# Plain scores issued four places earlier in a fused attention and FFN kernel

## The edit

Plain score n + 36 (and n + 37) now stands beside turned score n instead of n + 4: the loop issues plain scores from the first step on (n = 0 to 27) and no longer in the eighth (n = 28 to 31). The wide ring of six banks starts at 28 instead of 32. On VectorE the output work of group 0 (`outputs1(b, 0)`) comes after maximum 55 instead of 51, and the low part of the turned maxima (`max_low`) of groups 1 and 2 after maxima 42 and 58 instead of 38 and 54. One transpose of the next batch takes another bank.

```diff
@@ -41,7 +41,7 @@
-WIDE_FROM = 4 * NH - LEAD + GH
+WIDE_FROM = 4 * NH - LEAD
@@ -88,7 +88,7 @@
-PLACED = {"xt": (2, 6), ...
+PLACED = {"xt": (2, 5), ...
@@ -1262,12 +1262,12 @@
                             n = 4 * GH * g + GH * k + 2 * hp
-                            with_scores = GH <= n < WIDE_FROM
-                            if with_scores and hp == 0:
-                                scores_ahead(n - GH + LEAD)
+                            first = hp == 0 and n > 0
+                            if first and n + LEAD < 4 * NH:
+                                scores_ahead(n + LEAD)
                             scores_turned(g, k, hp)
-                            if with_scores and hp == 1:
-                                scores_ahead(n - GH + LEAD)
+                            if not first and n + LEAD < 4 * NH:
+                                scores_ahead(n + LEAD)
@@ -1610,9 +1610,9 @@
-                    if m == 4 * NH - 13:
+                    if m == 4 * NH - 9:
                         outputs1(b, 0)
-                    if m == FIRST + 5 or i == 6 and g >= 2:
+                    if m == FIRST + 5 or i == 10 and g >= 2:
                         max_low(g - 1)
```

More of the change, by code:

```diff
@@ L88, in misc_order @@
     return order
-PLACED = {"xt": (2, 6), "xh": (3, 0), "qk": (1, 2, 3, 4), "v1": (5, 7), "dup": (2, 2, 2, 2, 3, 4, 2, 3), "down": (4, 1, 2, 3), "mt": (2, 2, 3, 2)}
+PLACED = {"xt": (2, 5), "xh": (3, 0), "qk": (1, 2, 3, 4), "v1": (5, 7), "dup": (2, 2, 2, 2, 3, 4, 2, 3), "down": (4, 1, 2, 3), "mt": (2, 2, 3, 2)}
 LENT = {("rope", 1): 3, ("rope", 2): 4, ("wo1", 1): 3, ("wo1", 2): 4, ("wo1", 3): 5, ("proj", 2): 4, ("proj", 3): 5, ("wo0", 2): 0, ("wo0", 3): 6}
```

## The program it belongs to

```python
x = x + L0_attn(layernorm(x)) * silu(L0_ffn(layernorm(x)))
xn = layernorm(x)
Q, K, V = xn @ Wq + bq, xn @ Wk + bk, xn @ Wv + bv      # 16 heads of 16
scores = einsum('bhqd,bhkd->bhqk', q, k) / sqrt(16)
attn = softmax(scores, axis=-1)
out = einsum('bhqk,bhkd->bhqd', attn, v)
out = out.transpose(0, 3, 2, 1).reshape(b, s, 256)
s = out @ Wo + bo
E = gelu(xn @ W0.T + bias0) @ W1.T + bias1              # 1024 hidden
x = x + s * silu(E)
```

## Where the time went without the edit

| | |
|---|---|
| three runs | 844.63, 848.66, 849.16 us |
| median | 848.66 us |
| profiled execution | 849.16 us, span 847.3 us |
| PE busy | 783.4 us (92%) |
| DVE busy | 623.6 us (74%) |
| ACT busy | 465.8 us (55%) |
| POOL busy | 305.4 us (36%) |
| all row maxima (L1587), 256 | 161.3 us of DVE |
| all exponentials (L866), 256 | 132.9 us of ACT |

### Profiler output for the unedited kernel

One profiled execution on the slowest core, in us unless ns is written; L12 is line 12 of the kernel. 1 busy time (PEld: TensorE's weight loads), 2 busy tenths in 40 slices (PEclk: granted clock), 3 DMA queues, 4 the chain that ended last, 5 costly groups with the idle time before them and its releaser, 6 DMA issues.

```text
span 847.3 us, 13264 instructions
## 1 busy us (share of the span) xinstructions
PE 783.4 (92%) x4608; PEld 484.3 (57%) x4608; DVE 623.6 (74%) x1655; ACT 465.8 (55%) x946; POOL 305.4 (36%) x260
## 2 busy tenths in 40 slices
PE   4877766998999999999999999999999999999996
PEld 2454545773644766784644766784544666784543
DVE  6968687676885667678885677678885677678862
ACT  4773634244477777324487777324477777324483
POOL 0847554012201888300201988300201988200201
PEclk9978788799999999999999999999999999999999
DMA  8231000217400311007400311008400310008400
GB/s 269 77 79 29 26 1 26 82 43 224 109 3 20 95 56 33 2 0 248 102 3 20 95 57 32 1 1 257 93 3 26 90 32 1 1 1 249 101 3 26
DMA packets 56818, 55.37 MB, mean 65 GB/s; under 512 B 14256, under 2 KB 43312, under 8 KB 56752
## 3 DMA queue, kind: packets, MB, share of 16 engines
q1 hardware_dynamic: 52768, 49.63, 20.7%
q10 hardware_dynamic: 3664, 3.84, 1.6%
q0 software_dynamic: 320, 1.05, 0.4%
HBM read 39.00 MB, written 15.24 MB: 64 GB/s over the span
## 4 chain that ended last, share of the span: by engine, by line
PE 68%; DVE 14%; issue 8%; ACT 6%; POOL 2%; DMA 1%; SPq 0%; ACTq 0%; POOLq 0%; DVEq 0%
PE bank L916 13%; PE bank L1027 7%; PE bank L1013 6%; PE bank L951 5%; PE bank L1234 5%; PE bank L1218 5%; PE bank L1129 5%; PE bank L1157 4%; PE bank L1201 3%; PE bank L994 3%; PE bank L962 2%; PE bank L1206 2%; ACT region L757 2%; PE bank L976 2%; PE bank L1149 1%
## 5 line engine op out<-in xcount | busy, mean ns | idle before, releaser
L1587 DVE TENSOR_REDUCE mx<-bank 128x1 f32<-128x512 f32 x256 | 161.3, 685 | 28.0 <-PE bank L1157 22.9
L598 POOL TENSOR_TENSOR region<-region 128x512 f32<-128x512 f32 x80 | 105.8, 1322 | 170.6 <-DVE region L1410 165.9
L916 PE MATMUL bank<-xnT,wrope 128*128 128x512 f32 x320 | 149.7, 611 | 9.4 <-ACT region L740 7.7
L866 ACT ACTIVATE region<-bank 128x512 f32<-128x512 f32 x256 | 132.9, 603 | 25.5 <-PE bank L1206 24.2
L757 ACT ACTIVATE region<-region,nb 128x128 f32<-128x128 f32 x256 | 81.6, 390 | 91.0 <-DVE nb L1417 90.8
L916 PEld LDWEIGHTS bank<-xnT,wrope 128*128 128x128 f32 x320 | 59.3, 196 | 73.0 <-issue 68.4
L594 POOL TENSOR_TENSOR region<-region,sin_sb 128x512 f32<-128x512 f32 x60 | 82.0, 1367 | 31.7 <-ACT region L740 31.1
L627 POOL TENSOR_TENSOR region<-region,bo_bc 128x256 f32<-128x256 f32 x16 | 11.6, 728 | 204.5 <-DVE region L1466 204.5
L951 PE MATMUL bank<-region 128*128 128x128 f32 x512 | 76.7, 297 | 2.8 <-ACT region L752 1.4
L1403 DVE TENSOR_TENSOR region<-bank,cos_sb 128x512 f32<-128x512 f32 x80 | 54.3, 686 | 33.3 <-PE bank L916 33.0
L738 ACT ACTIVATE region<-bank 64x512 f32<-64x512 f32 x80 | 47.5, 594 | 52.2 <-DVE region L1403 37.9
(11 more groups left out here) (142 smaller groups left out, 1338.8 us busy)
## 6 DMA issues: line engine op xcount, KB each, us to landing
wrope<-in_wrope SPq DMA_DIRECT2D x80, 128.0 KB, 2.1
scratch<-region SPq DMA_DIRECT2D x16, 512.0 KB, 5.1
Qp<-scratch SPq DMA_DIRECT2D x56, 128.0 KB, 3.7
Kp<-scratch SPq DMA_DIRECT2D x56, 128.0 KB, 3.9
scratch<-region SPq DMA_DIRECT2D x16, 256.0 KB, 6.0
X<-in_x SPq DMA_DIRECT2D x4, 512.0 KB, 4.0
out<-X SPq DMA_DIRECT2D x16, 128.0 KB, 2.1
VW<-v_rows SPq DMA_DIRECT2D x16, 102.0 KB, 2.7
```

Source lines behind the costliest of these rows:

```text
L598: nc.gpsimd.tensor_tensor(dst, dst, tiles(sw[:, r % 2, :], i), ALU.add)\
L866: nc.scalar.activation(P1[:, n % 8, :], turned_bank(n)[:, :], ACT.Exp, scale=SCALE1)\
L916: mm = nc.tensor.matmul(misc(b, name)[:, 0:width], lhs(c), xnT[:, c, :], start=(c == 0), stop=(c == DC - 1))
L1587: nc.vector.tensor_reduce(mx1[:, g % 2, column:column + 1], scores_bank(m)[:, :], AX.X, ALU.max)\
```

## Expected

VectorE's row maxima were taken to bound each batch's opening: 1.0 us lost there less 0.60 us gained at the eighth step, perhaps 0.1 us more for output work, about +2 us in four batches on 848.66, so 850.6 us, 847.0 to 854.0.

## On the chip

The kernel now needs 1.2% more time.

The changed kernel takes 857.19 us (857.06 to 857.53), the kernel before 846.64 us (844.4 to 849.16) beside it: ratio 1.0125, interval 1.0087 to 1.0162. It is slower by about 1%. The kernel before varies by itself, together with its granted clock: in the later experiments it had a median of 849.59 us over 31 runs, with a mean clock of 0.977 in runs of 845 us and of 0.963 to 0.967 in most runs of 849 to 851 us. Against that median the distance is 7.6 us, which is also the distance of the two profiled spans, 854.9 - 847.3 us.

What follows compares the result with a forecast made beforehand.

Steps and rivals of the forecast that it cites:

- The sign and the engine: Opening of each batch: waits for VectorE's maxima cost more than is gained, net +0.4 us per batch; slower had chance 0.22.
- the eighth step: Eighth step of each batch's loop: losing its four plain scores shrinks it from 2.70 to 2.10 us, by 0.60 us.
- the tail: Steps behind the eighth in each batch: nothing becomes shorter, they run at the same 2.10 us.
- the moved output work: Output work moved within each batch: perhaps 0.1 us more per batch.
- The term of the opening: Ahead of batch 3's first attend: five maxima after the gate operation move it from 607.99 to near 609.0 us, 1.0 us later.
- the wait of plain score 43 for maximum 40: Opening of batch 3: maxima end at 608.69 us, then some 0.3 us for the last scores before the first attend.
- The net per batch: Opening's loss less the eighth step's gain: 1.0 - 0.60 = +0.4 us, perhaps 0.1 more from moved output work.
- The other side that was named: Opening: VectorE keeps up, the first attend does not move, each batch keeps 0.60 us, giving 846.3 us; faster had chance 0.11.

## Review

### Why the prediction was wrong

The forecast was 850.6 us, within 847.0 to 854.0 us; 857.19 us were measured. A step below is one key tile of the layer 1 loop, with four turned scores; the opening is what stands ahead of the first attend.

- **The main cause.** The change puts eight plain scores ahead of the first attend instead of four. Three banks hold the plain scores, so each waits for the row maximum of the one three places earlier, 0.62 us apiece on VectorE, and as TensorE works in program order, everything behind it waits too. The first attend of batch 3 came 6.22 us after the first turned score instead of 4.45 us, and the openings of the other three batches lost as much or more. With eight of these maxima narrowed to a quarter of their columns and nothing else changed, it came after 4.49 us and the kernel took 847.1 us instead of 857.2 us, the cost of the lower clock (below) being gone as well.
- **The sign and the engine were right.** It was forecast that VectorE would pace the opening, and that this would cost more than the eighth step, which loses its plain scores, gives back. The eighth step shrank by 0.59 us, against 0.60 us forecast, and the tail behind it stayed as it was. The 0.1 us per batch put down for the moved output work did not show: its step takes 3.85 us in both kernels.
- **The term of the opening was mis-sized: 1.0 us forecast, 1.77 us measured.** The forecast took the wait of plain score 43 for maximum 40 as the last one, with 0.3 us of work behind it. Maximum 40 came about when it was forecast, near 5.0 us after the first turned score (forecast 5.15), but it did not decide. What decided was the wait of plain score 41 for maximum 38: it ended 612.56 - 608.66 = 3.90 us after the first turned score, and two pairs of turned scores, a transpose and the last two plain scores had to follow it in order, another 614.88 - 612.56 = 2.32 us. Maximum 40 was done before they were through. The net per batch is then 1.77 - 0.59 = 1.2 us and not 0.4 to 0.5, so 4.8 us and not 2 us in four batches. With two turned scores put ahead of plain scores 40 and 41, the first attend came after 5.52 us and the kernel took 852.7 us, against 857.2 us.
- **The prediction had no term for the clock.** In the openings of batches 1 and 2 the granted clock fell to 1.2 GHz for some 3.4 us, which cost 1.54 and 1.10 us. A wait alone, added to the kernel before, with a hole of 1.64 us in TensorE, came with such a stretch in batch 1 (loop of 43.63 us instead of 42.2) and in no other batch. The forecast had TensorE wait for VectorE in the opening; what such waits do to the clock was not asked.
- **The sum as measured.** Four openings and eighth steps, 4.8 us, and the clock, 2.6 us, make 7.4 us of the 7.6 us between the two profiled spans. The remaining 3 us of the 10.5 us between the first medians (857.19 and 846.64 us) are the kernel before itself, which in 31 later runs took from 844.8 to 851.6 us, with a median of 849.59 us.
- **The other side that was named**, VectorE keeping up so that the opening moves by nothing, would have given 846.3 us. With eight narrowed maxima, where VectorE does keep up, the changed kernel took 847.1 us against 849.2 us of the kernel before with the same edit, and its loop in batch 3 took 40.51 us against 40.93 us. The idea of the change holds then, with 0.4 us per batch; the maxima's pace is what it failed on.

What stays open is the clock's part, 2.6 us. Holes of the same size in TensorE's work came with the lower clock in batches 1 and 2 of the changed kernel and not in 3 and 4; with the added wait much larger ones came with it in batch 1 alone; with the two turned scores put first, nearly as large ones did not come with it at all. Each kernel has one profiled execution, so how often this happens is not known either.

### What to carry to other kernels

When work is moved into the holes of an in-order queue, ask which semaphore each moved instruction waits on, and add to that wait's end all the work that stands behind it in the queue: the bound is the latest sum of the two, not the last wait. Independent work (here the turned scores) belongs ahead of an instruction that is paced by another engine. And a hole of TensorE can have a second price, the granted clock behind it, so compare the clock of the stretch in both traces before the steps are summed.

### What the runs showed of the hardware that was not expected

- The clock halved although TensorE was busy for 2.72 and 2.56 us of the two 3 us stretches ahead of it (batch 1 of the changed kernel), and stayed at full speed behind stretches of 2.38 and 2.90 us in batch 3. Holes over twice as large, from an added wait, halved it in one batch of four.
- The kernel before takes 844.8 to 851.6 us on one chip, in step with a mean granted clock of 0.977 down to 0.963: a spread near the size of the effect under study.
- A row maximum over 128 columns from a PSUM bank took 0.49 us for two, one over 512 columns 1.29 us for two: a quarter of the columns took 0.38 of the time.
